# Spectral y transform with image tiles as the stationary operand

### Which function is being tuned?

```python
def _afno(x, w1, b1, w2, b2):
    xp = x.transpose(0, 2, 3, 1)
    xf = jnp.fft.rfft2(xp, axes=(1, 2), norm='ortho')
    ...
    xm = xf[:, :m, :m]                       # m = 32
    xr, xi = (xm.real, xm.imag)
    o1r = _gelu(... xr, w1[0] ... xi, w1[1] ... + b1[0])
    ...
    out = jnp.fft.irfft2(of.reshape(B, H, Wf, C), s=(H, W), axes=(1, 2), norm='ortho')
    return (out + xp).transpose(0, 3, 1, 2)

def _forward(x, ...):
    h = _afno(_group_norm(x, gn1_w, gn1_b), afno_w1, afno_b1, afno_w2, afno_b2) + x
    f = _gelu(_c1(_group_norm(h, gn2_w, gn2_b), fe_w, fe_b))
    out = (two shared convolutions of f, averaged)
    out = out + (the 4 of 16 expert convolutions chosen by a gate, weighted)
    return out + h
```

### Which lines change?

The image becomes the stationary operand of the y transform, in pieces of 64 columns (a third of a row), and the y matrix the moving one with 64 columns. The result has x on its partitions, so the transposes, the first copy and their buffers go. The first two thirds of x lie on 128 partitions; the last third of two channels shares 128 partitions, 64 each. So the x transform multiplies in 128 rows and, for the last third, in 64. ScalarE makes one copy per group, from two PSUM banks that alternate with two others from group to group.

```diff
+XC = W // 3
+TS = CQ * 3
...
-    bx = bx.reshape(2, HH, 2 * KR).transpose(1, 0, 2)
+    bx = bx.reshape(3, XC, 2 * KR)
+    bx = np.stack([np.concatenate([bx[0], bx[1]]), np.concatenate([bx[2], bx[2]])], axis=1)
...
-        xt = [big_h[:, s * XT:(s + 1) * XT].rearrange("p (j u r x) -> p u j r x", u=2, j=2, r=YR) for s in range(SLOTS)]
+        xt = [big_h[:, s * XT:(s + 1) * XT].rearrange("p (c r x) -> p c r x", c=CQ, r=YR) for s in range(SLOTS)]
...
-        tt = big_f[0:HH, 0:2 * KR * C].rearrange("p (h k c) -> p h k c", h=2, k=KR)
-        o = 2 * KR * C
+        o = KR * NG * TS
+        tt = big_f[:, 0:o].rearrange("p (k n) -> p k n", k=KR)
...
             def f1(b, q):
-                s = q % SLOTS
+                s, bank = q % SLOTS, q % 2 * 2
                 pe.wait_ge(s_xt[s], (b * 2 + q // SLOTS + 1) * 32)
-                pe.wait_ge(s_t, OPEN + b * NG + q)
+                pe.wait_ge(s_tt, OPEN + b * NG + q - 1)
                 alone(pe)
-                for r in range(YR):
-                    for u, to in enumerate(halves):
-                        for k, rows in enumerate(halves):
-                            i = mm(ps[to, k, 0:2 * W], con["by"][rows, r * KR:(r + 1) * KR], xt[s][rows, u, :, r, :],
-                                   start=(r == 0), stop=(r == YR - 1))
+                for n in range(CQ + CQ // 2):
+                    for r in range(YR):
+                        for u, to in enumerate(halves):
+                            c, third = (n, u) if n < CQ else (2 * (n - CQ) + u, 2)
+                            for k, rows in enumerate(halves):
+                                i = mm(ps[to, bank + k, n * KR:(n + 1) * KR], xt[s][rows, c, r, third * XC:(third + 1) * XC],
+                                       con["by"][rows, r * KR:(r + 1) * KR], start=(r == 0), stop=(r == YR - 1))
                 i.then_inc(s_f1, 1)
-            def turn(b, q):
-                pe.wait_ge(s_t, OPEN + b * NG + q + 1)
-                pe.wait_ge(s_tt, OPEN + b * NG + q)
-                for xc in range(2):
-                    for c in range(CQ):
-                        i = nc.tensor.transpose(ps[0:HH, 2 + xc, c * P:(c + 1) * P], t_sb[q % 2][:, c, xc * HH:(xc + 1) * HH],
-                                                con["eye"][:, :])
-                i.then_inc(s_tr, 1)
             def modes(b, tiles):
                 def tile(q):
                     if tiles and q < NG:
                         f1(b + 1, q)
-                    if tiles and q >= 1:
-                        turn(b + 1, q - 1)
                 pe.wait_ge(s_tt, OPEN + (b + 1) * NG)
                 pe.wait_ge(s_gw, OPEN + b * GSTEPS - 1)
-                tt_k = tt.rearrange("p h (k r) c -> p h r k c", r=2)
-                for bank in range(2):
-                    for xc in range(2):
-                        for ri in range(2):
+                tt_k = tt.rearrange("p (k r) (g n) -> p r k g n", r=2, n=CQ + CQ // 2)
+                def two_thirds(bank, ri):
+                    for kh in range(2):
+                        k = kh * 16 + bank * 8
+                        mm(ps[kh * KR:(kh + 1) * KR, 4 + bank, :], con["bx"][:, ri * KR:(ri + 1) * KR],
+                           tt_k[:, ri, k:k + 8, :, 0:CQ], start=(ri == 0), stop=False)
+                def last_third(swap):
+                    for ri in range(2):
+                        for u, rows in enumerate(halves):
+                            bank = u ^ swap
                             for kh in range(2):
                                 k = kh * 16 + bank * 8
-                                i = mm(ps[kh * KR:(kh + 1) * KR, 4 + bank, :],
-                                       con["bx"][:, (xc * 2 + ri) * KR:(xc * 2 + ri + 1) * KR], tt_k[:, xc, ri, k:k + 8, :],
-                                       start=(xc + ri == 0), stop=(xc + ri == 2))
+                                i = mm(ps[kh * KR:(kh + 1) * KR, 4 + bank, :].rearrange("p (n u) -> p u n", u=2)[:, u],
+                                       con["bx"][rows, (2 + ri) * KR:(3 + ri) * KR], tt_k[rows, ri, k:k + 8, :, CQ:],
+                                       start=False, stop=(swap == 1 and ri == 1))
+                    return i
+                two_thirds(0, 0)
+                two_thirds(0, 1)
+                two_thirds(1, 0)
+                last_third(0).then_inc(s_third, 1)
+                two_thirds(1, 1)
+                pe.wait_ge(s_third, b + 1)
+                alone(pe)
+                i = last_third(1)
                 i.then_inc(s_f2, 1)
                 tile(0)
...
             def turned_out(b, q):
-                act.wait_ge(s_tr, OPEN + b * NG + q + 1)
+                act.wait_ge(s_f1, OPEN + b * NG + q + 1)
                 act.wait_ge(s_f2, OPEN + b)
-                for xc in range(2):
-                    src = ps[0:HH, 2 + xc, :].rearrange("p (c k) -> p k c", c=CG)
-                    dst = tt[:, xc, :, q * CG:(q + 1) * CG]
-                    i = a(dst, src, ACT.Copy)
-                i.then_inc(s_tt, 1)
+                bank = q % 2 * 2
+                a(tt[:, :, q * TS:(q + 1) * TS].rearrange("p k (a n) -> p a n k", a=2),
+                  ps[:, bank:bank + 2, 0:TS // 2 * KR].rearrange("p a (n k) -> p a n k", k=KR), ACT.Copy).then_inc(s_tt, 1)
```

More of the change, by code:

```diff
@@ L166, in constants @@
     index = np.tile(e[None, :], (P, 1))
-    named = dict(by=by, bx=bx.reshape(HH, 4 * KR), iy=iy, ix=ix, ws=ws, wx=wx,
+    named = dict(by=by, bx=bx.reshape(P, 4 * KR), iy=iy, ix=ix, ws=ws, wx=wx,
                  grp_top=grp_top, grp_all=same, eye=eye, top=top, before=before, slot=slot,
@@ L271, in build @@
         w_sel = sb("w_sel", [P, TOPK, E * E // 2])
-        first = {"by": (P, YR * KR), "bx": (HH, 4 * KR), "iy": (P, 2 * H), "grp_top": (P, P), "grp_all": (P, P),
+        first = {"by": (P, YR * KR), "bx": (P, 4 * KR), "iy": (P, 2 * H), "grp_top": (P, P), "grp_all": (P, P),
                  "eye": (P, P), "top": (P, 1)}
@@ L291, in build @@
         g_last = big_h[:, 2 * RING * STEP - GSTEPS * PAIR:2 * RING * STEP].rearrange("p (g n) -> p g n", n=PAIR)
-        tt = big_f[0:HH, 0:2 * KR * C].rearrange("p (h k c) -> p h k c", h=2, k=KR)
-        o = 2 * KR * C
+        o = KR * NG * TS
+        tt = big_f[:, 0:o].rearrange("p (k n) -> p k n", k=KR)
         xk_modes = big_f[:, o:o + NM].rearrange("p (k c) -> p k c", c=C)
         x_modes, h_modes, o1, s_modes, tmp1, st_modes = (big_f[:, o + n * NM:o + (n + 1) * NM] for n in range(2, 8))
-        t_sb = [big_f[:, o + (8 + n) * NM:o + (8 + n) * NM + CQ * W].rearrange("p (c x) -> p c x", x=W) for n in range(2)]
         wgt_s, wgt_x = (y[:, 0].rearrange("p j n -> p (j n)") for y in y_buf[:2])
@@ L307, in build @@
         s_gst, s_glast = sem("g_stored"), sem("last_g_stored")
-        s_f1, s_t, s_tr, s_tt = sem("f1_done"), sem("t_written"), sem("t_turned"), sem("turned_written")
+        s_f1, s_tt, s_third = sem("f1_done"), sem("turned_written"), sem("first_last_thirds_added")
         s_square = sem("squared")
@@ L422, in _ @@
             pe.sem_inc(s_f2, OPEN)
-            pe.sem_inc(s_tr, OPEN)
             pe.sem_inc(s_srow, OPEN)
             def f1(b, q):
-                s = q % SLOTS
+                s, bank = q % SLOTS, q % 2 * 2
                 pe.wait_ge(s_xt[s], (b * 2 + q // SLOTS + 1) * 32)
-                pe.wait_ge(s_t, OPEN + b * NG + q)
+                pe.wait_ge(s_tt, OPEN + b * NG + q - 1)
                 alone(pe)
-                for r in range(YR):
-                    for u, to in enumerate(halves):
-                        for k, rows in enumerate(halves):
-                            i = mm(ps[to, k, 0:2 * W], con["by"][rows, r * KR:(r + 1) * KR], xt[s][rows, u, :, r, :],
-                                   start=(r == 0), stop=(r == YR - 1))
-                i.then_inc(s_f1, 1)
-            def turn(b, q):
-                pe.wait_ge(s_t, OPEN + b * NG + q + 1)
-                pe.wait_ge(s_tt, OPEN + b * NG + q)
-                for xc in range(2):
-                    for c in range(CQ):
-                        i = nc.tensor.transpose(ps[0:HH, 2 + xc, c * P:(c + 1) * P], t_sb[q % 2][:, c, xc * HH:(xc + 1) * HH],
-                                                con["eye"][:, :])
-                i.then_inc(s_tr, 1)
+                for n in range(CQ + CQ // 2):
[5 more added lines that the diff above has]
+                                       con["by"][rows, r * KR:(r + 1) * KR], start=(r == 0), stop=(r == YR - 1))
+                i.then_inc(s_f1, 1)
             def modes(b, tiles):
@@ L540, in _ @@
                 f1(0, q)
-                if q:
-                    turn(0, q - 1)
-            turn(0, NG - 1)
             pe.wait_ge(s_const, CONSTS)
@@ L633, in _ @@
             a = nc.scalar.activation
-            act.sem_inc(s_t, OPEN)
             act.sem_inc(s_tt, OPEN)
@@ L638, in _, with turned_out @@
             act.sem_inc(s_gelu, OPEN)
-            def t_out(b, q):
+            def turned_out(b, q):
```

(17 more changed lines are left out.)

### What does the profiler show before the change?

One profiled execution on the slowest core, in us unless ns is written; L12 is line 12 of the kernel. 1 busy time (PEld: TensorE's weight loads), 2 busy tenths in 40 slices (PEclk: granted clock), 3 DMA queues, 4 the chain that ended last, 5 costly groups with the idle time before them and its releaser, 6 DMA issues.

```text
span 1727.0 us, 40335 instructions
## 1 busy us (share of the span) xinstructions
PE 1515.0 (88%) x16336; PEld 596.7 (35%) x16336; DVE 1472.0 (85%) x1614; ACT 1301.7 (75%) x1463; POOL 145.7 (8%) x159
## 2 busy tenths in 40 slices
PE   4799999997667999899899989998998999899886
PEld 2344454443332333233223323332332333233211
DVE  3677766664457999999899989989998998999898
ACT  1355555553357899799889989997998899799897
POOL 3021212222201000100100010000001000000100
PEclk8999999999898999999999999999999999999999
DMA  9999999995941874478087448718753772676034
GB/s 213 222 253 228 255 257 258 279 269 110 250 89 22 195 183 119 104 193 217 7 196 196 123 92 205 185 37 186 188 144 70 199 181 68 159 188 171 4 98 122
DMA packets 92636, 282.26 MB, mean 163 GB/s; under 512 B 13784, under 2 KB 14112, under 8 KB 90448
## 3 DMA queue, kind: packets, MB, share of 16 engines
q1 hardware_dynamic: 83744, 252.92, 59.5%
q0 software_dynamic: 8752, 27.34, 5.5%
HBM read 179.56 MB, written 100.66 MB: 162 GB/s over the span
## 4 chain that ended last, share of the span: by engine, by line
PE 57%; ACT 20%; issue 10%; DVE 7%; POOL 3%; DMA 3%; SPq 0%; POOLq 0%; DVEq 0%; ACTq 0%; PEldq 0%
PE ps L596 32%; ACT y_buf L708 17%; PE ps L558 7%; PE ps L570 6%; PE ps L435 4%; DVE big_h L947 3%; PE ps L445 2%; DMA big_h<-x 2%; POOL g_scratch L760 2%; POOL gt L771 1%; ACT big_f L699 1%; PE ps L492 1%; PE ps L497 1%; PE ps L509 1%; PE ps L535 1%
## 5 line engine op out<-in xcount | busy, mean ns | idle before, releaser
L708 ACT ACTIVATE y_buf<-ps,w_sel 128x1024 f32<-128x1024 f32 x576 | 621.7, 1113 | 80.3 <-PE ps L596 80.3
L596 PE MATMUL ps<-big_f,w_sel 64*64 64x512 f32 x4608 | 608.4, 618 | 79.4 <-ACT y_buf L708 79.4
L947 DVE SCALAR_TENSOR_TENSOR big_h<-y_buf,gate,big_h 128x2048 f32<-128x2048 f32 x288 | 661.7, 2348 | 1.0
L708 ACT ACTIVATE y_buf<-ps,w_cols 128x1024 f32<-128x1024 f32 x288 | 314.4, 1113 | 74.1 <-PE ps L596 38.8
L596 PE MATMUL ps<-big_f,w_sh 64*64 64x512 f32 x2304 | 306.1, 606 | 32.4 <-ACT y_buf L708 31.6
L947 DVE SCALAR_TENSOR_TENSOR big_h<-y_buf,big_h 128x2048 f32<-128x2048 f32 x144 | 325.1, 2287 | 10.4 <-ACT y_buf L708 8.6
L596 PEld LDWEIGHTS ps<-big_f,w_sel 64*64 64x64 f32 x4608 | 140.5, 134 | 456.2 <-ACT y_buf L708 313.5
L810 DVE CUSTOM_DVE_ANT_0 big_h<-big_h 128x576 f32<-128x576 f32 x256 | 178.0, 755 | 42.7 <-DMA big_h<-x 37.8
L929 DVE SCALAR_TENSOR_TENSOR big_h<-big_h,gt,ps 128x1024 f32<-128x1024 f32 x144 | 183.9, 1277 | 35.5 <-PE ps L558 35.1
L699 ACT ACTIVATE big_f<-ps,gt 128x1024 f32<-128x1024 f32 x144 | 159.5, 1108 | 19.6 <-PE ps L570 19.6
L435 PE MATMUL ps<-big_h,c_by 64*64 64x384 f32 x1536 | 145.4, 510 | 28.5 <-DMA big_h<-x 28.5
(11 more groups left out here) (151 smaller groups left out, 715.6 us busy)
## 6 DMA issues: line engine op xcount, KB each, us to landing
big_h<-x SPq DMA_DIRECT2D x128, 576.0 KB, 9.2
big_h<-x SPq DMA_DIRECT2D x144, 512.0 KB, 7.9
out<-big_h SPq DMA_DIRECT2D x144, 512.0 KB, 6.0
g_all<-g_scratch SPq DMA_DIRECT2D x32, 768.0 KB, 10.9
g_scratch<-g_all POOLq DMA_DIRECT2D x84, 256.0 KB, 8.3
g_scratch<-big_h POOLq DMA_DIRECT2D x12, 256.0 KB, 10.0
w_sel<-p_experts SPq DMA_DIRECT2D x32, 32.5 KB, 1.7
y_buf<-k_ws POOLq DMA_DIRECT2D x1, 512.0 KB, 11.2
```

The source lines that it names most:

```text
L596: i = mm(ps[to, 2 * c + q, :], w[rows, :], big_f[rows, v * PAIR + p * BANK:v * PAIR + (p + 1) * BANK], start=True, stop=True)
L708: a(y_buf[m % YBUFS][:, :, c, :], ps[:, 2 * c:2 * c + 2, :], ACT.Gelu, bias=bias).then_inc(s_gelu, 1)
L947: stt(hv, y_buf[m % YBUFS].rearrange("p q j n -> p q (j n)"), 0.5 if i < SBLOCKS else gate[:, k:k + 1], hv, MUL, ADD)\
```

### How fast was the old version?

| | |
|---|---|
| median of 3 runs | 1731.04 us (1730.89 to 1732.65) |
| the profiled execution | 1728.67 us, span 1727.0 us |
| TensorE (PE) busy | 1515.0 us, 88% |
| VectorE (DVE) busy | 1472.0 us, 85% |
| ScalarE (ACT) busy | 1301.7 us, 75% |
| y transform, line 435 | 1536 matmul records |
| transposes, line 445 | 512 records |
| first copy, line 643 | 64 of 813 ns |
| second copy, line 651 | 128 of 588 ns |

### What did the forecast say?

TensorE was taken to set the spectral stage's pace; with it cut to 41 us, transfers hold a batch at about 45.7 us, 3.5 us less over some 6.5 batches: 23 us less, 1708 us, between 1694 and 1728.

### What happened to the run time?

New time over old: 1.122, so slower.

The changed kernel takes 1942.71 us (1938.64 to 1945.04), 1.122 times the time before (95% interval 1.120 to 1.124), where 1708 us was forecast.

What follows compares the result with a forecast made beforehand.

Steps and rivals of the forecast that it cites:

- TensorE sets the pace, the transfers are close behind: Spectral stage before the change: of 49.3 us a batch, TensorE is busy 141.36 of 150 us, DMA engines at 0.91.
- A group of 144 records takes 2.6 us: New y transform, per channel group: 18 ns a record, against 3.2 us for old transform and transposes; 5 us saved per batch.
- The x transform, 5.3 us by the forecast: Spectral stage, per batch: 7.09 us becomes 3.5 us plus about 1.8 us, so 1.8 us saved.
- TensorE would need 41 us: Spectral stage, per batch: 49.3 us less 8 us from y transform, x transform and the 1.14 us wait for ScalarE.
- The transfers allow 45.7 us a pass, 23 us less in all: Spectral stage: traffic takes 43 to 46 us a batch, so 3.5 us saved over some 6.5 batches.
- The way to the other side: New y transform: 32 ns a record, 4.7 us a group, 9 us more a batch, kernel 1788 us; chance of slower 0.10.

### Why was the prediction wrong?

The cause. The change made TensorE's loop over the batches longer, from 1090 to 2912 matmul and weight-load instructions a pass, and that program no longer stays on the chip. It is fetched anew in each pass, in 13 blocks of 16 KB, and TensorE stands still for most of them: 53 of the 54 gaps of over 0.9 us in the loop end 1.2 to 1.9 us after a block has landed. A pass takes 78.5 us instead of 49.3, over seven passes 204.7 of the 216 us lost. Three runs close the case from both sides. The kernel before with its image cut into 64-column pieces, 3010 instructions a pass and nothing else new, took 1982 us and fetched 14 blocks a pass. The changed kernel with the same columns in 24 matmuls a group instead of 72, 1376 instructions a pass, fetched none and took 1722 us; in 36 matmuls a group, 1760 instructions a pass, it fetched nine blocks a pass and took 1796 us.

Where the time of a pass went. One pass before, then two after (stretch, length, busy time and records of each engine, granted clock, DMA share, GB/s):

```profile
254.72:304.00 49.28, 46.40 (x545) 23.67 (x545) 35.24 (x103) 26.73 (x35) 10.93 (x14) 1.00 1.00 254
```

```profile
240.20:398.30 158.10, 104.75 (x2912) 74.62 (x2912) 70.75 (x204) 47.03 (x38) 21.94 (x29) 0.80 0.70 163
```

A pass is 79.05 us long here, 29.8 us more. Of these, 23.8 are idle time of TensorE (26.7 instead of 2.9; 25.5 of the 26.7 are gaps that end with "issue"), and 6.0 are longer busy time (52.4 instead of 46.4). The busy time is longer although the new work is shorter: at full clock a group's 144 records take 2.28 us, where the old group and its transposes took 2.17 + 1.05 us. In these passes a group took 3.25 us on average (52.0 us for 16 groups), 7.8 us a pass more than at full clock, which is about what the shorter work would have saved. The granted clock was 0.80 on average in this stage, a mix of 1.2 and 2.4 GHz, in a program whose matmul streams are broken by idle gaps of 1 to 7 us; where the program stayed on the chip it was 0.95 and 1.00.

Point by point:

- TensorE sets the pace, the transfers are close behind: half right for the kernel before. TensorE was busy for 46.4 of 49.3 us, but the transfers were not behind: the forecast took the DMA share of 0.91 from a long stretch, and over one pass alone it was 1.00 at 254 GB/s. The run with 24 matmuls a group, without fetches, cut TensorE's busy time to 40.4 us a pass, and the pass became only 1.5 us shorter.
- A group of 144 records takes 2.6 us: right, a little high; with its instructions at hand it takes 2.28 us. The x transform, 5.3 us by the forecast, takes 4.57 + 1.16 + 1.11 + 1.16 = 8.0 us behind the gap at the head of the pass, but 2.90 + 1.16 + 1.11 + 1.16 = 6.3 us as listed, with overlaps, from 256.63 to 262.56 = 5.9 us, in the run without fetches: 1.1 us saved over the old 7.0 us, not 1.8.
- TensorE would need 41 us: this step failed. The sum costed each instruction by its time in the engine and took it for granted that the instructions are there, so their fetching stood in it at nothing. Nothing in it counted them: 72 matmuls a group in place of 12 and 8 transposes. TensorE took 79.05 us a pass, 26.7 of them idle.
- The transfers allow 45.7 us a pass, 23 us less in all: mis-sized even without the fetches. In the run with 24 matmuls a group, which streams the same columns but leaves part of the transform out, the program stays, and the pass took 47.8 us with the DMA share at 1.02 and 262 GB/s, and TensorE waited up to 2.89 us for VectorE. The kernel gained 0.5%, not 1.3%. Whether the transfers alone or VectorE's chain with them hold it there was not separated.
- The way to the other side is that weights of 64 columns do not load side by side: the direction came true, by another mechanism. This way rested on 32 ns a record; with its instructions at hand a record took 2.28 us / 144 = 16 ns.

ScalarE's copy to scattered places is not the cause. It takes 1498 ns a group, in place of one copy of 813 and two of 588 ns, and the run with 24 matmuls a group, which took 1722 us, has the same copy.

How such a stall is read. An engine's gap ended by "issue", inside a stream of matmuls that wait for nothing, 126 to 128 matmul records (with as many weight loads) after the one before, or twice that, and the instruction queue among the DMA queues with a block that lands just ahead of each restart: that is a program that comes too slowly. The Trainium skill says on the page "Runtime: NRT & Kernel Launch", section "Instruction fetch mechanics", that instructions come in blocks of 16 KB, 256 instructions. The trace agrees (0.79 MB in 48 blocks, gaps about 256 records apart). The same section of the Trainium skill also says that a taken branch whose target is outside the current window of two pages forces a fetch first. The trace agrees for the long loop, with 6.2 to 6.9 us at the head of a pass, but the measurement differs on the two pages: a loop of 1474 matmuls and weight loads, over five blocks long, jumped back with no fetch. There the Trainium skill also gives TensorE room for 2048 instructions. Here a pass of 1474 stayed and one of 1760 did not (1518 and 1798 with the waits, register instructions and the jump that the trace lists), so this loop could not use all of that room; a pass need not begin at the edge of a block, and nine blocks were fetched for the second. And the Trainium skill calls the fetch mostly hidden. Here it was not, as the matmuls of a block were done in 2.1 us while blocks came every 6.1 us.

Why a block costs so much is open in part. With a quarter of the image bytes loaded, blocks came every 4.8 us and the kernel took 1784 us, so the image loads, which move at the same time, are a part of the price. The traces show where, in the stretches of one block from restart to restart (22 of the changed kernel, 29 with a quarter of the loads; medians): the next block's transfer began 3.6 us after the restart, with a quarter of the loads 1.5 us; it took 1.3 and 1.0 us; and TensorE went on 1.4 us after it had landed, in both. Whether the block stands in line behind the image loads was not shown, and the rest was not taken apart.

### What carries over to other kernels?

Count the instructions of one pass of a hardware loop before cutting its matmuls smaller: here passes of up to 1474 matmuls and weight loads were free of fetches after the first, and 1760 cost over 10 us a pass. A float32 matmul counts fourfold, since it stands as two matmuls and two weight loads. The price is higher where other transfers run at the same time, and the gaps came with a lower granted clock, which lengthened the busy time as well.

### What was not expected of the hardware?

The stalls are not bound to the loop. In the straight code ahead of it, the changed kernel's first x transform starts at 76.85 us instead of 64.32 us, and its y transform there waits 3 to 5 us in front of each 128 matmul records:

```profile
41.07 3.69 PE L439 MATMUL ps<-c_by,big_h 64*64 64x64 f32 x127 [3.13 <-issue]
50.05 3.56 PE L439 MATMUL ps<-c_by,big_h 64*64 64x64 f32 x128 [5.29 <-issue]
57.11 3.45 PE L439 MATMUL ps<-c_by,big_h 64*64 64x64 f32 x128 [3.50 <-issue]
```

In this stretch of TensorE's timeline the code runs straight on, with no jump, and the next block is still not there when the one before is done. Blocks land at 48.47 and 55.48 us, 1.6 us ahead of the second and third row. The convolution stage is straight code too and keeps its length (1274 us from its first matmul to the end, before and after). From 700 us on 93 blocks come in, one in 13 us, and none of the waits of TensorE that the trace lists there ends with "issue". Most of its matmuls have 512 columns, so that a block of them should last longer; no run tests this.
